# Zero-weight matmuls between the steps of an attention, and two of its quads taken pair by pair

## The chip, the cores and the metric

The kernel runs on the 8 cores of one Trainium2 chip, each core on its own, with no traffic between them. The metric is the device time of the slowest core, in microseconds (us), the lower the better.

## What is computed

The reference is a stack of eight residual layers on 4 sequences of 512 tokens with 128 features; two cores share a sequence and compute the same until the last layers. The change touches two of them, both attentions with 16 heads of 8 features:

```python
scores = einsum('bhqk', q, k) / sqrt(8);  probs = softmax(scores);  ctx = einsum(probs, v)
```

The first ("rope") turns q and k by position tables and has one level of 512 tokens. The second ("levels") runs the same softmax attention on four levels, the sequence subsampled to 64, 128, 256 and 512 tokens, and adds the levels up, each upsampled to the next. All other layers (a phase memory, four mixtures of experts, a time mix and a channel mix) are left as they are.

## The kernel before

A core holds the activations transposed, features on the 128 partitions and tokens along the free side. Both attentions are the function `attention`. Heads lie in a stack: the 16 heads are 4 *quads* (places along the free side) of 4 *groups* (32 partitions each). The work is cut into *steps*. A step of the 512-token level is one quad, one tile `t` of 128 keys and one *pair* of groups (`Step.pair`; its two `half`s are groups 2·pair and 2·pair+1). The order of steps is quad, then tile, then pair, so two steps in a row are the two pairs of the same quad and tile and cover all four groups. Rope has 32 steps, levels 44 (2, 2, 8 and 32).

Each step passes through four kinds of work:

- **maxima** (`peak_scores`, L1073, on TensorE): scores with queries down the partitions, 32 rows of the array for each half, then a `tensor_reduce` on VectorE for each half (`found`, L1356). The two PSUM banks for it, `PEAKS` and `PEAKS+1`, are single: the next step's half waits for the reduce of the last one. When all steps of a `Peaks` group are done, the maxima are split into a high and a low part (L1366, L1367), turned by TensorE (`peaks_turned`, L1086), copied by ScalarE (L1247) and added to the queries by GpSimd (L1440). `Peaks` groups have 8 steps (a whole quad) on the 512-token level, at most 4 on the others.
- **scores** (`scores`, L1104): transposed scores, now less their maximum. They wait for `peak_rows` of the step's group.
- **exp** on ScalarE (`exponentials`, L1255), 128 x 1024.
- **contexts** (`contexts`, L1123): values times probabilities. A matmul has 128 rows and 32 columns of the array, the columns of the output's group. Four of them go out together, one for each of the four groups, at four places of the array's columns.

TensorE's order is written out as *slots* from -7 to the number of steps. In slot `s` it issues: scores of step s+3 (`LAG`), the maxima that fall in the slot (`batches_in`), late picks of heads (levels, slots -5, -3, 0, 1, 8, 9, 16, 17: two full 128 x 128 matmuls of 512 columns in each, L1057 and L1058), a turning, averages (L1130) in some slots, and from slot 1 on half of the contexts of a pair of steps. The maxima run at least 7 slots ahead (`AHEAD`), spread evenly over the slots that are free. For rope before: all 8 steps of the first group in slot -7, then one step in each slot from -6 to 17. Turnings are in slots -6, 2, 10 and 18.

`k.keep_warm` (L98) is a filler that was there before: bf16 matmuls of an identity, 128 x 128 with 512 columns, whose output nobody reads. `attention` has 14 of them ahead of the picks, none in the slots.

Of the kernel before, what the change touches and what calls it, by code (L numbers as in the profile page):

```python
# [20 lines left out]
BF16 = mybir.dt.bfloat16  # L21
# [4 lines left out]
P = 128  # L26
# [749 lines left out]
FILLERS = 14  # L776

# [56 lines left out]
class Bank:  # L834


    def __init__(self, number, level, quads):
        self.number, self.level, self.quads = number, level, quads
        self.first_step = self.last_step = None

# [8 lines left out]
def attention_fills(k, pool, spread, picked):  # L849

    step, arrived = k.count_of("pool_step"), k.count_of("picks_in")
    for s in spread:
        last = pool.memset(s[:, :, :], 0.0)
    last.then_inc(step.sem, 1)
    pool.wait_ge(step.sem, step.at(1))
    for s in spread:
        for quad in range(QUADS):
            at = quad * P + (quad * HD + ROWS // 2) % ROWS
            pool.memset(s[:, :, at:at + P].rearrange("p t (g w) -> p t g w", w=ROWS)[:, :, :, 0:HD], 1.0)
    pool.tensor_copy(k.ident_r[:, :], k.ident_bf[:, :])  # L860
    pool.wait_ge(arrived.sem, arrived.at(2))
    pool.tensor_copy(k.picks[:, :, :, :, :].rearrange("p o q h w -> p (o q h w)"), picked[:, :])


def attention(k, bundles_of, x, natural, one_rows, rope=None, combine=None):
# [9 lines left out]

    banks, steps = [], []
    for level in levels:
# [6 lines left out]
        for first in range(0, len(blocks), by_quad):  # L884
            for n in range(first, first + by_quad, per_step):
                for pair in range(2):
                    bank = next(b for b in level_banks if blocks[n][0] in b.quads)
                    if bank.first_step is None:
                        bank.first_step = len(steps)
                    bank.last_step = len(steps)  # L890
                    steps.append(Step(level, pair, blocks[n:n + per_step], bank))
# [5 lines left out]
    for level in levels:  # L897
        own = [n for n, step in enumerate(steps) if step.level is level]
        together = min(2 * level.tiles if level.tiles == 4 else 4, len(own))
        for n in range(0, len(own), together):  # L900
            part = own[n:n + together]
            peaks.append(Peaks(len(peaks), [steps[m] for m in part], part[0], part[0]))
# [37 lines left out]
    with ExitStack() as st:  # L940
# [73 lines left out]
        with nc.Block() as block:  # L1014

            @block.tensor
            def _(pe):
# [10 lines left out]

                def projected(bundle, w):
# [78 lines left out]
                def contexts(step, part):  # L1108
# [5 lines left out]
                    assert step % 2 == 0 and steps[step + 1].blocks == blocks and steps[step + 1].bank is bank  # L1114
# [3 lines left out]
                    for i in range(first, first + several):  # L1118
                        quad, t = blocks[i]
                        at = quad // 2 * level.seq if level.in_one else 0  # L1120
                        for group in range(GROUPS):
                            values = level.spread[0:level.tile, t, quad * P + group * ROWS:quad * P + (group + 1) * ROWS]
                            last = pe.matmul(ps[group * ROWS:(group + 1) * ROWS, CONTEXT + bank.number % 2, at + columns.start:at + columns.stop], values,  # L1123
                                             probs[0:level.tile, (step + group // 2) % RINGS, group % 2, i * level.seq + columns.start:i * level.seq + columns.stop],
                                             start=(step == bank.first_step and part == 0 and i == 0), stop=True, skip_group_check=True)
# [302 lines left out]
            def _(pool):  # L1428
# [7 lines left out]
                for g in peaks:  # L1436
                    stack = g.level.queries[:, g.cut()[0], :]
                    pool.wait_ge(sig("rows_copied").sem, sig("rows_copied").at(g.number + 1))
                    rows = rows_in_sb[:, g.number % 2, 0:len(g.quads) * g.level.seq].rearrange("p (q n) -> p q n", n=g.level.seq)
# [229 lines left out]
def build(nc, args):  # L1669
    with ExitStack() as stack:  # L1670
# [79 lines left out]
        k.ident_r = k.sb("ident_r", [P, P], F32R, stack=room)  # L1750
        to_natural = k.sb("to_natural", [P, 4, P], stack=room)
# [203 lines left out]
```

## Time and profile before

| | us |
|---|---|
| median of 3 runs (lowest, highest) | 578.65 (578.08, 584.13) |
| the profiled execution | 574.25 |
| span of its slowest core (core 6) | 572.5 |
| spans of all its cores | 555.6 to 572.5 |
| outside the span | 1.75 |

The profile shows core 6 unless a row says otherwise. The rope attention's slots lie between about 133 and 219 us of the span, those of levels between about 293 and 419 us. TensorE's granted clock is given as a share of 2.4 GHz: 1.00 is 2.4 GHz and 0.50 is 1.2 GHz; a value between is a stretch with some of both. Matmuls of different places in the array run at the same time, and the ends of matmuls are modelled, so what is read here are distances from start to start.

### The profile page before, as it was taken

To read this page: it belongs to the slowest core of one execution; us is meant where nothing else is said; L and a number is where in the kernel's file an instruction comes from. 1 tells how busy PE (TensorE), PEld (TensorE's weight loads), DVE (VectorE), ACT (ScalarE), POOL (GpSimd) and SP (SyncE) were. 2 spreads that over 40 slices of the span, in tenths; PEclk is the share of its full clock that TensorE was granted. 3 is DMA by queue.
4 is the path that set the end of the run, shared out by engine and by line. 5 is a ranking of instruction groups with operands and counts; after the bars stand their busy time and mean duration, and the time that the engine had idled before them with its cause. 6 is when DMAs were issued, how large, how long until landed. Compare 5 with 4: busy or idle time off the path is not lost. (4 is left out here: it accounts for less than half of the span.)

```text
span 572.5 us, 6964 instructions; the slowest of 8 cores (555.6 to 572.5 us)
## 1 busy us (share of the span) xinstructions
PE 488.2 (85%) x2387; PEld 291.7 (51%) x2387; DVE 330.2 (58%) x611; ACT 270.4 (47%) x451; POOL 189.6 (33%) x165
## 2 busy tenths in 40 slices
PE   4758698988999998999889799989996989876797
PEld 2446366744433334677576443433354566533587
DVE  3771659747766302687356557434026699875567
ACT  3344555632355554555333337436434555542555
POOL 2470449830000000486201000000004589652065
PEclk9868979998555559999885558656588999996999
DMA  4720033010000000250200000000009455010065
GB/s 124 229 86 0 0 113 109 2 37 0 0 1 1 2 0 0 50 175 0 87 1 2 0 1 1 1 0 1 0 3 311 124 98 110 9 53 0 2 103 74
DMA packets 13682, 27.35 MB, mean 48 GB/s; under 512 B 1824, under 2 KB 4520, under 8 KB 13520
## 3 DMA queue, kind: packets, MB, share of 16 engines
q1 hardware_dynamic: 13648, 26.91, 18.2%
q8 instruction: 19, 0.31, 0.2%
q14 instruction: 15, 0.12, 0.1%
HBM read 26.69 MB, written 0.22 MB: 47 GB/s over the span
## 5 line engine op out<-in xcount | busy, mean ns | idle before, releaser
L1356 DVE TENSOR_REDUCE peak<-ps 128x1 f32<-128x512 f32 (+3 forms) x152 | 97.1, 679 | 57.1 <-PE ps L1073 57.0
L528 POOL TENSOR_TENSOR hl<-hw,hh 128x512 fp32r<-128x512 f32 (+1 forms) x76 | 105.3, 1407 | 49.4 <-ACT hh L430 49.4
L1255 ACT ACTIVATE probs<-ps 128x1024 f32<-128x1024 f32 (+1 forms) x76 | 76.8, 1011 | 75.6 <-PE ps L1104 75.5
L1073 PE MATMUL ps<-keys,queries 32*128 32x512 f32 (+3 forms) x192 | 77.1, 605 | 9.0 <-DVE peak L1356 7.6
L1123 PE MATMUL ps<-probs,spread 128*32 128x256 f32 (+2 forms) x640 | 73.5, 560 | 1.0 <-ACT keys L1229 1.0
L1440 POOL TENSOR_TENSOR queries<-queries,peak_rows 128x512 fp32r<-128x512 f32 (+1 forms) x12 | 14.7, 1221 | 166.6 <-ACT peak_rows L1247 166.6
L430 ACT ACTIVATE hh<-hw 128x512 fp32r<-128x512 f32 (+1 forms) x80 | 45.6, 570 | 48.1 <-DVE hw L493 46.8
L493 DVE TENSOR_TENSOR hw<-hw,row_ring 128x512 f32<-128x512 f32 (+1 forms) x60 | 58.9, 982 | 5.1 <-DMA row_ring<-expert_rows 3.1
L1104 PE MATMUL ps<-queries,keys 32*128 32x512 f32 (+3 forms) x192 | 59.3, 631 | 0.1
L481 DVE TENSOR_TENSOR hw<-sg,u_ps 128x512 f32<-128x512 f32 (+1 forms) x80 | 48.2, 607 | 10.6 <-PE u_ps L364 6.0
L1073 PEld LDWEIGHTS ps<-keys,queries 32*128 32x128 f32 (+1 forms) x192 | 34.8, 256 | 29.5 <-DVE peak L1356 26.6
L1104 PEld LDWEIGHTS ps<-queries,keys 32*128 32x128 f32 (+1 forms) x192 | 24.9, 273 | 47.5 <-issue 40.8
L410 ACT ACTIVATE sg<-g_ps 128x512 f32<-128x512 f32 (+1 forms) x80 | 42.1, 529 | 12.5 <-PE g_ps L364 11.8
L264 POOL TENSOR_TENSOR w_lo<-raw_weights,w_hi 128x768 fp32r<-128x768 f32 x13 | 23.8, 1835 | 58.7 <-DVE w_hi L251 57.5
L354 PE MATMUL g_ps<-x_hi,w_hi 128*128 128x512 f32 (+1 forms) x80 | 33.6, 419 | 5.6 <-issue 4.5
L378 PE MATMUL o_ps<-hl,w_hi 128*128 128x512 f32 (+1 forms) x80 | 30.8, 385 | 5.9 <-POOL hl L528 5.7
L1123 PEld LDWEIGHTS ps<-probs,spread 128*32 128x32 f32 (+1 forms) x640 | 16.4, 136 | 29.6 <-issue 27.0
L364 PE MATMUL g_ps<-x_lo,w_hi 128*128 128x512 f32 (+1 forms) x80 | 30.7, 384 | 0.2
L374 PE MATMUL o_ps<-hh,w_hi 128*128 128x512 f32 (+1 forms) x80 | 29.5, 369 | 0.9 <-ACT hh L430 0.9
L355 PE MATMUL g_ps<-x_hi,w_lo 128*128 128x512 f32 (+1 forms) x80 | 30.0, 375 | 0.0
L354 PE MATMUL u_ps<-x_hi,w_hi 128*128 128x512 f32 (+1 forms) x80 | 29.8, 373 | 0.0
L355 PE MATMUL u_ps<-x_hi,w_lo 128*128 128x512 f32 (+1 forms) x80 | 29.8, 373 | 0.0
(289 smaller groups left out, 790.4 us busy)
## 6 DMA issues: line engine op xcount, KB each, us to landing
row_ring<-expert_rows SPq DMA_DIRECT2D x37, 256.0 KB, 4.0
raw_weights<-in_mlp SPq DMA_DIRECT2D x20, 384.0 KB, 8.8
row_ring<-expert_rows SPq DMA_DIRECT2D x17, 128.0 KB, 4.4
mats_levels<-in_mats_levels SPq DMA_DIRECT2D x1, 1216.0 KB, 5.4
mats_mixing<-in_mats_mixing SPq DMA_DIRECT2D x1, 832.0 KB, 4.5
mats_first<-in_mats_first SPq DMA_DIRECT2D x1, 768.0 KB, 4.4
row_ring<-expert_rows SPq DMA_DIRECT2D x3, 192.0 KB, 4.2
picked_bf<-in_picks SPq DMA_DIRECT2D x1, 512.0 KB, 11.2
```

What stands on the lines that cost most here:

```text
L354: pe.matmul(at, weight(w_hi, j, which), hi[:, :], start=True, stop=False)
L355: pe.matmul(at, weight(w_lo, j, which), hi[:, :], start=False, stop=False)
L410: act.activation(sg[:, j % RING, :], g_ps[:, j % 2, 0:width], ACT.Silu).then_inc(sig("silu").sem, 1)
L430: act.activation(hh[:, j % RING, :], hw[:, j % RING, :], ACT.Copy).then_inc(sig("h_hi").sem, 1)
L481: dve.tensor_tensor(hw[:, slot, :], sg[:, slot, :], u_ps[:, j % 2, 0:width], ALU.mult).then_inc(sig("silu_up" if j < weights.routed else " ...
L493: dve.tensor_tensor(hw[:, slot, :], hw[:, slot, :], row, ALU.mult).then_inc(sig("weighted").sem, 1)
L528: pool.tensor_tensor(hl[:, slot, :], hw[:, slot, :], hh[:, slot, :].bitcast(F32), ALU.subtract).then_inc(sig("h_lo").sem, 1)
L1073: last = pe.matmul(ps[0:level.tile, PEAKS + half, i * level.seq:(i + 1) * level.seq], level.queries[rows, quad, level.at(t)], level.keys[r ...
L1104: last = pe.matmul(score_ps(step, half)[:, i * level.seq:(i + 1) * level.seq], level.keys[rows, quad, level.at(t)], level.queries[rows, qu ...
L1123: last = pe.matmul(ps[group * ROWS:(group + 1) * ROWS, CONTEXT + bank.number % 2, at + columns.start:at + columns.stop], values, probs[0:l ...
L1255: act.activation(probs[0:tile, step % RINGS, :, 0:used], ps[0:tile, at:at + 2, 0:used], ACT.Exp, scale=SOFTMAX_SCALE).then_inc(sig("probs" ...
L1356: dve.tensor_reduce(to, of, AX.X, ALU.max).then_inc(sig("peak_found").sem, 1)
```

## The change

1. **Fillers in the slots.** `keep_busy` issues matmuls with a stationary 128 x 128 bf16 tile of zeros and 512 moving columns into the context bank, adding zeros: 4 at the end of each slot from -6 to -1, 1 at the end of each slot from 0 on (not in the very last). In slots up to 0 it first waits for `values_by_act`. In rope's slot -7 there are 4 `keep_warm` fillers behind each step's maxima. GpSimd clears the tile of zeros once, in an earlier layer.
2. **Pair by pair.** In the last quad of the 512-token level, and in rope's first quad too, the steps are ordered pair 0 for all four tiles, then pair 1. Two steps in a row are then two tiles of the same pair, and the four context matmuls that go out together go to two groups, each twice.
3. **A group of maxima for each pair** in those quads: 4 steps for a `Peaks` group in place of 8. The rows that GpSimd adds are cut to the groups concerned.

By the planning code the maxima of rope then lie: 4 steps in slot -7, one in each of -6 to -3, two in each of -2 to 1, one in each of 2 to 9, one in each of 10, 12, 14 and 16, one in each of 18 to 21. Turnings: slots -6, -2, 2, 10, 18 and 22. In levels only the end changes: one each in slots 22, 24, 26 and 28 and in 30 to 33.

```diff
+WARM_FIRST = 4
+WARM = 1
+    pool.memset(k.zeros[:, :], 0.0)
+    def pair_by_pair(level, quad):
+        return level.tiles == 4 and (quad == QUADS - 1 or (rope is not None and quad == 0))
...
+            parts = [(n, pair) for n in range(first, first + by_quad, per_step) for pair in range(2)]
+            if pair_by_pair(level, blocks[first][0]):
+                parts.sort(key=lambda part: part[1])
...
-        together = min(2 * level.tiles if level.tiles == 4 else 4, len(own))
+            several = 2 * level.tiles if level.tiles == 4 and not pair_by_pair(level, steps[own[0]].blocks[0][0]) else 4
...
+                def keep_busy(slot, n):
+                    if slot <= 0:
+                        pe.wait_ge(sig("values_by_act").sem, sig("values_by_act").at(count))
+                    for _ in range(n):
+                        pe.matmul(ps[:, CONTEXT + banks_before(slot) % 2, :], k.zeros[:, :], k.ident_bf[:, :].unsqueeze(1).to_broadcast([P, BANK // P, P]),
+                                  start=False, stop=True, skip_group_check=True)
...
                     for i in range(first, first + several):
-                        quad, t = blocks[i]
-                        for group in range(GROUPS):
+                        for own, half in ((0, 0), (0, 1), (1, 0), (1, 1)):
+                            quad, t = steps[step + own].blocks[i]
+                            at, group = quad // 2 * level.seq if level.in_one else 0, steps[step + own].group(half)
...
-                    for batch in batches_in.get(slot, ()):
+                    for n, batch in enumerate(batches_in.get(slot, ())):
                         peak_scores(*batch)
+                        if rope and slot == start:
+                            k.keep_warm(pe, ps[:, CONTEXT + 1, :], WARM_FIRST)
...
+                    if start < slot < total:
+                        keep_busy(slot, WARM_FIRST if slot < 0 else WARM)
```

## Rows read from the trace of the kernel before

**Rows 1.** The page, span in 40 slices: TensorE busy and its granted clock.

```profile
PE   4758698988999998999889799989996989876797
PEclk9868979998555559999885558656588999996999
```

**Rows 2.** Windows, core 6: length, busy (count) of PE, PEld, DVE, ACT, POOL; PEclk.

```profile
199.00:211.00 12.00, 12.00 (x72) 3.28 (x70) 0.00 (x0) 7.14 (x7) 0.00 (x0) 0.50 0.00 1
347.40:358.40 11.00, 10.71 (x88) 4.50 (x84) 8.96 (x16) 8.40 (x11) 1.28 (x1) 1.00 0.01 1
```

**Rows 3.** Windows of core 6: a fall of the clock, a rise, ahead of a fall.

```profile
138.00:140.00 2.00, 1.71 (x4) 0.70 (x4) 1.84 (x3) 0.00 (x0) 0.00 (x0) 0.76 0.00 0
...
346.00:348.00 2.00, 1.95 (x15) 0.52 (x15) 1.29 (x2) 1.02 (x1) 0.00 (x0) 0.69 0.00 0
...
358.00:360.00 2.00, 0.82 (x4) 0.41 (x5) 1.29 (x2) 1.60 (x2) 0.00 (x0) 1.00 0.00 0
```

**Rows 4.** Timeline of rope's start: start, length, engine, line, what, count [idle before].

```profile
134.05 5.80 DVE L1356 TENSOR_REDUCE peak<-ps 128x1 f32<-128x512 f32 x9 [1.90 <-PE ps L1073]
...
145.50 0.18 DVE L1366 TENSOR_SCALAR peak_parts<-peak 128x16 fp32r<-128x16 f32 x1
...
158.05 1.08 PE L1123 MATMUL ps<-probs,spread 128*32 128x256 f32 x8
...
159.06 0.79 PE L1104 MATMUL ps<-queries,keys 32*128 32x512 f32 x2
...
159.79 1.11 PE L1086 MATMUL ps<-ident_r,peak_parts 128*128 128x128 f32 x4
```

**Rows 5.** PE timeline of rope, core 6, at 1.2 GHz.

```profile
173.69 0.79 PE L1104 MATMUL ps<-queries,keys 32*128 32x512 f32 x2
...
200.43 0.79 PE L1104 MATMUL ps<-queries,keys 32*128 32x512 f32 x2
...
202.16 0.79 PE L1104 MATMUL ps<-queries,keys 32*128 32x512 f32 x2
202.89 1.08 PE L1123 MATMUL ps<-probs,spread 128*32 128x256 f32 x8
...
213.42 2.08 PE L1130 MATMUL ps<-bank_sums,to_natural 128*128 128x256 f32 x4
```

**Rows 6.** Line 1123 from 200 to 206 us: min/median/max ns of one record.

```profile
L1123 PE MATMUL ps<-probs,spread x32: 634/634/635, 199.4 to 205.1; 128*32 128x256 f32 x32
```

**Rows 7.** PE timeline of core 6 at 2.4 GHz, two slots with maxima.

```profile
347.44 0.50 PE L1104 MATMUL ps<-queries,keys 32*128 32x512 f32 x2
...
350.36 0.50 PE L1104 MATMUL ps<-queries,keys 32*128 32x512 f32 x2
```

**Rows 8.** PE timeline of core 0 at 2.4 GHz, a slot without maxima.

```profile
390.10 0.64 PE L1123 MATMUL ps<-probs,spread 128*32 128x256 f32 x8
390.67 0.50 PE L1104 MATMUL ps<-queries,keys 32*128 32x512 f32 x2
391.10 0.64 PE L1123 MATMUL ps<-probs,spread 128*32 128x256 f32 x8
```

**Rows 9.** Timeline of core 6: fillers of the kernel before, at 2.4 GHz.

```profile
125.65 2.54 PE L98 MATMUL ps<-ident_bf 128*128 128x512 bf16 x11
```

**Rows 10.** Windows of core 6 at the start of levels.

```profile
292.60:296.00 3.40, 2.63 (x31) 2.22 (x30) 2.36 (x7) 1.04 (x6) 0.00 (x0) 1.00 0.00 0
296.00:298.00 2.00, 2.00 (x12) 1.82 (x11) 1.31 (x3) 0.38 (x1) 0.72 (x1) 0.51 0.00 0
```

**Rows 11.** PE timeline of levels: scores of step 0 (slot -3) and of step 12 (slot 9).

```profile
302.97 0.64 PE L1104 MATMUL ps<-queries,keys 32*64 32x64 f32 x8
...
342.94 0.79 PE L1104 MATMUL ps<-queries,keys 32*128 32x512 f32 x2
```

**Rows 12.** Windows with the exps alone (line 1255), steps 12 to 43: core 6, core 0.

```profile
343.80:415.50 71.70, 31.80 (x32) 0.64 0.00 1
343.80:400.10 56.30, 31.46 (x32) 0.93 0.00 1
```

More of the change, by code:

```diff
@@ L884, in attention @@
         for first in range(0, len(blocks), by_quad):
[L885 to L891, printed above, removed]
+            parts = [(n, pair) for n in range(first, first + by_quad, per_step) for pair in range(2)]
+            if pair_by_pair(level, blocks[first][0]):
+                parts.sort(key=lambda part: part[1])
+            for n, pair in parts:
+                bank = next(b for b in level_banks if blocks[n][0] in b.quads)
+                if bank.first_step is None:
+                    bank.first_step = len(steps)
+                bank.first_of_pair.setdefault(pair, len(steps))
+                bank.last_step = len(steps)
+                steps.append(Step(level, pair, blocks[n:n + per_step], bank))
     total = len(steps)
@@ L898, in attention @@
         own = [n for n, step in enumerate(steps) if step.level is level]
-        together = min(2 * level.tiles if level.tiles == 4 else 4, len(own))
-        for n in range(0, len(own), together):
-            part = own[n:n + together]
+        while own:
+            several = 2 * level.tiles if level.tiles == 4 and not pair_by_pair(level, steps[own[0]].blocks[0][0]) else 4
+            part, own = own[:several], own[several:]
             peaks.append(Peaks(len(peaks), [steps[m] for m in part], part[0], part[0]))
@@ L1113, in contexts @@
                         first, several, columns = 0, 1, slice(part * level.seq // 2, (part + 1) * level.seq // 2)
-                    assert step % 2 == 0 and steps[step + 1].blocks == blocks and steps[step + 1].bank is bank
+                    assert step % 2 == 0 and steps[step + 1].bank is bank
                     if step == bank.first_step and part == 0:
@@ L1118, in contexts @@
                     for i in range(first, first + several):
[L1119 to L1121 removed]
+                        for own, half in ((0, 0), (0, 1), (1, 0), (1, 1)):
+                            quad, t = steps[step + own].blocks[i]
+                            at, group = quad // 2 * level.seq if level.in_one else 0, steps[step + own].group(half)
                             values = level.spread[0:level.tile, t, quad * P + group * ROWS:quad * P + (group + 1) * ROWS]
                             last = pe.matmul(ps[group * ROWS:(group + 1) * ROWS, CONTEXT + bank.number % 2, at + columns.start:at + columns.stop], values,
[L1124 to L1125 removed]
+                                             probs[0:level.tile, (step + own) % RINGS, half, i * level.seq + columns.start:i * level.seq + columns.stop],
+                                             start=(step + own == bank.first_of_pair[steps[step + own].pair] and part == 0 and i == 0), stop=True, skip_group_check=True)
                     last.then_inc(sig("context_sums").sem, 1)
```

7 lines of the change are left out of this document (5 added, 2 removed).

## Prediction

> **What bounds it now.** First the page's slices [rows 1]: in the two attentions TensorE is busy nearly throughout, yet its clock stands at 0.5, 1.2 GHz. Windows sharpen that [rows 2]: in rope's end PE is busy 12.00 of 12.00 us at 1.2 GHz, while in levels the same kind of slot ran at 2.4 GHz. So these stretches are bound by TensorE's stream at the low clock, and "busy" does not by itself bring the high one. What does it cost? At 1.2 GHz a slot without maxima has 0.73 us of scores (202.16 to 202.89) [rows 5] and 1.01 us of contexts (158.05 to 159.06) [rows 4], 1.74 us. At 2.4 GHz the same slot takes 1.00 us (0.57 and 0.43) [rows 8]. With maxima, slots 9 to 21 of rope took 173.69 to 200.43, 2.06 us each with two turnings [rows 5], against 1.46 us at 2.4 GHz [rows 7]. That 1.46 is nearly VectorE's limit: nine reduces in 5.80 us are 0.64 each, two to a step [rows 4]. So a held clock is worth some 0.5 to 0.7 us a slot. How much comes of it hangs on what the change puts into the slots.
>
> **What the clock did before.** It fell at about 139 us, when for 5 us TensorE had only the maxima of slot -7, two matmuls for each 1.3 us of reducing [rows 3, 4]. It stayed low for all of rope's slots [rows 1]. In levels it stayed high with contexts, scores and maxima in each 1.46 us [rows 2], fell after a stretch with a pause (PE busy 0.82 of 2.00) [rows 3], and fell at the start, where maxima stand alone again [rows 10]. Thin work at 2.4 GHz loses the clock, and at 1.2 GHz even closely packed small tiles don't regain it.
>
> **Price of the parts.** A filler: eleven start to end in 2.54 us are 0.22 us each at 2.4 GHz [rows 9]; I take twice that, 0.43, at 1.2 GHz, where the trace has none. Contexts pair by pair: eight records of 0.634 us take 1.08 us [rows 4, 6], two rounds of four at a time, one for each group's columns. When four matmuls use only two places of columns, the rounds double: 1.01 becomes 1.87 us, and at 2.4 GHz 0.57 becomes 1.00. No row shows two at a time; below the bound is no gain at all from going two ways (3.4 us), above it nothing lost (1.01); I take the doubling, as the eight records go out four at a time and not all together. It hits 8 slots for each such quad: slots 1 to 8 and 25 to 32 of rope, 37 to 44 of levels. In a 1.2 GHz slot nothing hides it, PE being busy all the time [rows 2]. The clearing of the zeros on GpSimd lies in an earlier layer with nothing queued behind it that ends late, and is nothing; uncovered it would be under 1 us. `values_by_act`, which the new fillers await up to slot 0, was already awaited by the turning of slot -6; queued behind it are the next maxima and then VectorE, and it costs nothing unless ScalarE's four copies ran late. GpSimd's additions are for 64 rows in place of 128 in two more turnings, off the path.
>
> The Trainium skill's page "TensorEngine Tiling (Array Packing)", section "Tiling Modes" (Key Properties), says that changing the mode of tiling drains the engine, which speaks against a 128-column filler between 32-column contexts and 32-row scores. What rows give for such a change is the 0.15 us by which 1.01 exceeds two rounds of 0.43. With 0.15 more for each of some 67 fillers' places the sum below would be 10 us more; without it, as it stands. I take nothing, as the contexts already pay one change of mode in each slot, and leave 0 to 10 us for the range.
>
> **Rope, slot by slot.** (a) Slots -7 to 1. Before, 134.05 to 159.06, 25.0 us [rows 4]. Now the 8 steps of slots -7 to -3 go at about 1.5 us (the reduces' 1.3 and a little, as the next maxima come only behind 0.86 us of fillers), 12.1 us. The other 8 steps lie two to a slot in slots -2 to 1: 2.6 us of reduces, and between slots VectorE waits for fillers, scores and the first maxima: 3.4, 3.4 (and 0.3 of a turning), then 3.5 and 5.0 with the contexts pair by pair. Sum 27.7: +2.7. The first scores come some 6 us sooner, but the first contexts (slot 1) stand behind all 16 steps' maxima in either kernel, so nothing is won by that. (b) Here the clock decides. Slots 0 and 1 have one filler in 3 to 5 us bound by reduces, the kind of stretch that lost the clock at 139. I expect it to hold through the slots with four fillers to a step and fall between slots -1 and 1. (c) Slots 2 to 8, at 1.2 GHz: 0.73 + 1.87 + 0.43 = 3.03 each, 0.5 once where scores and maxima want the same rows, a turning of 1.05 (159.79 on) [rows 4]: 22.8 against 14.6 (159.06 to 173.69): +8.2. (d) Slots 9 to 21: 1.01 + 0.73 + 0.43 = 2.17, 13 times, and two turnings, 30.3, against 26.7: +3.6. The maxima no longer wait here, as PE is slower than VectorE. I take the clock to come back only in slots 18 to 21, where each slot has contexts, scores, maxima and a filler. (e) Slots 22 to 28, at 2.4 GHz: three of 0.57 + 0.43 + 0.25, four of 1.68 with the contexts pair by pair, a turning of 0.6: 11.1 against 12.1 (200.43 on, seven of 1.74): -1.0. (f) Slots 29 to 32: four of 1.25 and two averages of 1.06 (half of the 2.08 of 213.42) [rows 5], 7.1 against some 6.5: +0.6. Rope together: 2.7 + 8.2 + 3.6 - 1.0 + 0.6 = +14.1.
>
> **Levels.** (g) Its slot -7 has no fillers, and the clock had fallen just behind it [rows 10]. With the clock low, slots -6 to -1 get 24 fillers of 0.43, 10.3 us, of which reduces that were waited for anyway hide some 1.5: +8.8. Slots 0 to 8: nine of 0.43, 1 hidden: +3; the two picks of slots 8 and 9, behind which the clock rose before [rows 3], may act with the fillers a slot sooner: -1.3. So 10.5 us on the stretch that ends with slot 9 at 342.94 [rows 11]. (h) From there, core 6 took 71.7 us for 32 exps at a clock of 0.64, core 0 56.3 us at 0.93 [rows 12]. All at 2.4 GHz would be 54.5; fillers where no maxima cover them add 3, the pair-by-pair slots up to 40 add 2.5, renewed falls at the averages 3: 63. Slots 41 to 44 add 1. So -7.7.
>
> **Sum.** 14.1 + 10.5 - 7.7 = +16.9 us on the profiled execution's 574.25 (span 572.5 and 1.75 around it): 591.2. The median of the runs stands 4.4 above that execution, so 595.5; I say 596.
>
> **Rivals.** 1. *The clock doesn't come back in rope.* For it: from 159 to 217 us it never did, with PE always busy [rows 1]. Slots 22 to 28 then cost 19.7 (+7.6 in place of -1.0), 29 to 32 13.2 (+6.7 in place of +0.6): 14.7 more, 611. Chance 0.15. 2. *It comes back early*, by slot 12 of rope and for parts of levels' start: slots 12 to 21 take 14.4 in place of 22.8, levels' start 4 us less: 583. Chance 0.18. 3. *The holders hold throughout*, the case on the other side. Its place is slots -1 to 1 of rope: if one filler a slot keeps 2.4 GHz there, (a) is +0.9, (c) 7 of 1.85 and the turning, -0.8, (d) -7.5, and levels' start, halved in its streams, about -9, its rest -10: with (e) and (f) -26.8, 552. For it speaks that the stretch with 1.46 us slots held; against it that slots 0 and 1 are two to three times as long for hardly more work. Chance 0.12. The Trainium skill's page "TensorE: Matmul & The Clock Gate", section "Why this matters for your kernels", asks for no idle gaps between bursts of matmuls; by that rule alone these slots, whose gaps are short, would hold and this rival's time would come out. Rope's end, 12.00 of 12.00 busy at 1.2 GHz [rows 2], speaks against reading busy time so. 4. *Zeros don't hold the clock*: the change doesn't do what it says, everything stays or falls as before with all fillers and double rounds at 0.43 and 0.86: rope +35, levels +27, 640. Chance 0.05.
>
> **How the numbers follow.** My forecast has 0.50. The range from 568 to 616 takes in rivals 1 and 2, the drains and the spread of my own sum, and leaves out 3 and 4. A measurement tells about 1% (5.8 us) from no change. Faster by over 1%: rival 3 and a little of 2, 0.15; within 1%: most of 2 and my own low edge, 0.17; slower 0.68.
>
> **What would show it.** In the profile after: contexts x8 of slots 1 to 8 lasting about twice as long as now at the same clock; TensorE at 1.00 up to about 145 us and 0.50 behind it; 3.0 us between the scores of slots 2 to 8; a rise, if any, near slots 18 to 21; in levels 1.7 us of fillers behind each of slots -6 to -1 at 0.50. I am wrong if the clock stays at 1.00 through slots 0 and 1, or if the doubled rounds run four at a time after all.

## The result

The changed kernel took 590.85 us (median of 4 runs, 587.74 to 595.50) beside 578.37 us for the kernel before (4 runs, 576.86 to 584.13): 1.023 times as long, 95% interval 1.014 to 1.032. The forecast was 596 us, with a range of 568 to 616, and "slower" at 0.68. Size and sign came out; how they came about is another matter, as most of the terms below did not. Here and below, medians and ranges are of all executions, while ratios, intervals and times called undisturbed leave out those in which some cores ran longer at a lower granted clock (the profiled one of e3: 0.82 and 0.83 on its cores 1 and 0, 0.86 to 0.89 on the others).

The profiled execution took 590.28 us, its slowest core (core 3) 588.5 us of it, against 574.25 and 572.5. The mean of the eight spans went from 566.7 to 580.6 us.

The page of the kernel after, slices of the span, answers to [rows 1]:

```profile
PE   3977798989899998999898889989995889885797
...
PEclk9578889999659999999785556987999899986989
```

The clock now stands near full through most of rope (slices 10 to 15, counted from 1), with a dip of two slices (11 and 12), where it was at 0.5 for five (11 to 15). In levels (slices 21 on) the low part at the start is no shorter than it was (22 to 25, before 22 to 24), while the second one, slices 26 to 29 before, is mostly gone.

Windows of core 3 (length, busy time and count of PE, PEld, DVE, ACT, POOL, then the granted clock), which answer to [rows 2, 3]:

```profile
144.00:151.00 7.00, 6.38 (x26) 2.32 (x26) 5.85 (x11) 1.02 (x1) 0.98 (x1) 1.00 0.00 0
151.00:159.00 8.00, 7.22 (x21) 2.94 (x20) 3.41 (x6) 2.54 (x3) 1.26 (x1) 0.50 0.01 2
...
168.10:178.30 10.20, 10.20 (x43) 3.88 (x42) 3.86 (x6) 3.63 (x4) 1.26 (x1) 0.50 0.00 0
178.30:206.30 28.00, 27.70 (x224) 10.67 (x222) 16.96 (x30) 18.78 (x20) 2.54 (x2) 1.00 0.01 1
```

The clock falls at 151 us and is back at 178.3, for good. On the other cores it falls at 148.4 to 153.7 and is back at 169 to 178.

TensorE's timeline of core 3 (start, length, line, what) in rope: line 1045 are the fillers, 1092 maxima, 1123 scores, 1142 contexts.

```profile
142.85 1.04 PE L1045 MATMUL ps<-ident_bf,zeros 128*128 128x512 bf16 x4
143.82 0.49 PE L1092 MATMUL ps<-keys,queries 32*128 32x512 f32 x2
...
148.49 0.50 PE L1123 MATMUL ps<-queries,keys 32*128 32x512 f32 x2
...
150.01 1.09 PE L1092 MATMUL ps<-keys,queries 32*128 32x512 f32 x2 [0.53 <-DVE peak L1379]
...
151.95 1.93 PE L1045 MATMUL ps<-ident_bf,zeros 128*128 128x512 bf16 x4
153.81 0.79 PE L1123 MATMUL ps<-queries,keys 32*128 32x512 f32 x2
...
158.95 0.79 PE L1123 MATMUL ps<-queries,keys 32*128 32x512 f32 x2
...
162.26 0.61 PE L1045 MATMUL ps<-ident_bf,zeros 128*128 128x512 bf16 x1
162.80 0.79 PE L1123 MATMUL ps<-queries,keys 32*128 32x512 f32 x2
...
165.73 1.92 PE L1142 MATMUL ps<-probs,spread 128*32 128x256 f32 x8
167.59 0.61 PE L1045 MATMUL ps<-ident_bf,zeros 128*128 128x512 bf16 x1
168.13 0.79 PE L1123 MATMUL ps<-queries,keys 32*128 32x512 f32 x2
...
178.72 0.50 PE L1123 MATMUL ps<-queries,keys 32*128 32x512 f32 x2
...
179.16 1.06 PE L1142 MATMUL ps<-probs,spread 128*32 128x256 f32 x8
180.15 0.39 PE L1045 MATMUL ps<-ident_bf,zeros 128*128 128x512 bf16 x1
180.47 0.50 PE L1123 MATMUL ps<-queries,keys 32*128 32x512 f32 x2
...
186.03 0.50 PE L1123 MATMUL ps<-queries,keys 32*128 32x512 f32 x2
...
206.34 0.50 PE L1123 MATMUL ps<-queries,keys 32*128 32x512 f32 x2
```

From start to start, contexts pair by pair take 1.86 us at 1.2 GHz (165.73 to 167.59) and 0.99 at 2.4 GHz (179.16 to 180.15), against 1.01 and 0.57 before [rows 4, 8]. A single filler takes 0.54 us (162.26 to 162.80) or 0.32 (180.15 to 180.47), while four in a row at 2.4 GHz take 0.97, so 0.24 each (142.85 to 143.82).

Where the stages begin on core 3, from the timelines of VectorE and TensorE: the first maxima of rope and of levels, then fillers and maxima in levels' start, and the scores of its step 12. The first line answers to [rows 4], the last to [rows 11].

```profile
135.91 1.29 DVE L1379 TENSOR_REDUCE peak<-ps 128x1 f32<-128x512 f32 x2 [1.90 <-PE ps L1092]
...
300.71 0.75 DVE L1379 TENSOR_REDUCE peak<-ps 64x4 f32<-64x256 f32 x2 [1.66 <-PE ps L1092]
```

```profile
306.62 1.93 PE L1045 MATMUL ps<-ident_bf,zeros 128*128 128x512 bf16 x4
308.48 0.80 PE L1092 MATMUL ps<-keys,queries 32*128 32x256 f32 x4
...
361.89 0.79 PE L1123 MATMUL ps<-queries,keys 32*128 32x512 f32 x2
```

In levels' start the four fillers of a slot last 1.86 us (306.62 to 308.48), at the low clock, and the next maxima stand behind them. Windows with the exps alone, steps 12 to 43 of levels, on the cores 3 and 4, answer to [rows 12]:

```profile
362.80:430.00 67.20, 32.75 (x32) 0.90 0.00 1
...
348.20:414.40 66.20, 32.76 (x32) 0.92 0.00 1
```

The clock is at 0.90 to 0.92 now, and yet no core comes near the 56.3 us that core 0 of before took at 0.93: the eight take 66.2 to 67.3. What is in the slots, more than the clock, sets this stretch now.

**Where the time went.** Stages as means over the eight cores, worked out from the timelines (us). The rope columns are its first reduce to its exp 5, to exp 12, to exp 24, to its last contexts; those of levels are its first reduce to its exp 3, to exp 12, to its last contexts (exps counted from 0). The experiments of the next section stand in the same table.

| kernel | rope | parts | levels | parts |
|---|---|---|---|---|
| before | 84.4 | 26.3, 14.6, 25.0, 18.5 | 120.8 | 18.8, 31.7, 70.3 |
| after | 87.3 | 32.2, 16.7, 18.8, 19.5 | 131.9 | 25.0, 33.1, 73.8 |
| e1_fillers_only | 73.0 | 26.3, 11.6, 20.0, 15.0 | 125.4 | 24.5, 32.7, 68.2 |
| e2_pairs_only | 75.0 | 28.2, 14.7, 15.9, 16.2 | 123.2 | 18.8, 31.6, 72.7 |
| e4_hold_double | 80.3 | 28.5, 13.5, 18.8, 19.5 | 131.4 | 25.1, 32.6, 73.7 |
| e5_levels_from_9 | 73.0 | 26.3, 11.6, 20.0, 15.0 | 118.8 | 18.8, 31.7, 68.4 |
| e7_no_steady | 68.2 | 26.3, 10.3, 18.5, 13.1 | 124.4 | 18.8, 31.6, 74.0 |
| e8_first_quad_pairs | 72.2 | 28.3, 14.5, 17.8, 11.6 | 117.9 | 18.7, 31.7, 67.5 |
| e9_split_order | 70.6 | 27.0, 14.2, 17.8, 11.6 | 120.7 | 18.7, 31.6, 70.3 |
| e10_start_and_late | 68.2 | 26.3, 10.3, 18.5, 13.1 | 119.8 | 18.8, 31.6, 69.4 |
| e11_sparse | 74.2 | 26.3, 11.0, 19.9, 17.1 | 120.9 | 18.7, 31.6, 70.6 |

Of the 13.8 us by which the mean span grew, rope has 2.9 and levels 11.1.

### The profile page after: what moved, and what is told of

The parts are those of the page before. It is cut to its first block and busy times, and to the rows that moved or that the text cites. A ratio compares the mean times of both kernels' runs of the same rounds, so it can differ in the third digit from the quotient of the medians.

```text
span 588.5 us, 7300 instructions; the slowest of 8 cores (573.4 to 588.5 us)
## 1 busy us (share of the span) xinstructions
PE 507.5 (86%) x2539; PEld 299.5 (51%) x2539; DVE 331.9 (56%) x617; ACT 271.9 (46%) x454; POOL 193.4 (33%) x169
## 5 line engine op out<-in xcount | busy, mean ns | idle before, releaser
L1379 DVE TENSOR_REDUCE peak<-ps 128x1 f32<-128x512 f32 (+3 forms) x152 | 96.8, 679 | 84.9 <-PE ps L1092 84.4
L1464 POOL TENSOR_TENSOR queries<-queries,peak_rows 128x512 fp32r<-128x512 f32 (+2 forms) x15 | 18.4, 1228 | 192.6 <-ACT peak_rows L1270 192.6
L1142 PE MATMUL ps<-probs,spread 128*32 128x256 f32 (+2 forms) x640 | 66.9, 426 | 1.0 <-ACT keys L1252 1.0
L1092 PE MATMUL ps<-keys,queries 32*128 32x512 f32 (+3 forms) x192 | 58.8, 518 | 8.5 <-DVE peak L1379 8.1
L1045 PE MATMUL ps<-ident_bf,zeros 128*128 128x512 bf16 x124 | 51.8, 473 | 0.0
L410 ACT ACTIVATE sg<-g_ps 128x512 f32<-128x512 f32 (+1 forms) x80 | 42.1, 530 | 13.8 <-PE g_ps L364 13.0
L1123 PE MATMUL ps<-queries,keys 32*128 32x512 f32 (+3 forms) x192 | 45.1, 506 | 0.0
L1092 PEld LDWEIGHTS ps<-keys,queries 32*128 32x128 f32 (+1 forms) x192 | 27.4, 231 | 23.2 <-DVE peak L1379 21.1
L1045 PEld LDWEIGHTS ps<-ident_bf,zeros 128*128 128x128 bf16 x124 | 12.3, 109 | 42.2 <-issue 40.9
L1142 PEld LDWEIGHTS ps<-probs,spread 128*32 128x32 f32 (+1 forms) x640 | 19.8, 119 | 27.4 <-issue 19.5
L1123 PEld LDWEIGHTS ps<-queries,keys 32*128 32x128 f32 (+1 forms) x192 | 19.8, 228 | 25.0 <-issue 19.8
```

Of the source, the lines that this page charges most:

```text
L410: act.activation(sg[:, j % RING, :], g_ps[:, j % 2, 0:width], ACT.Silu).then_inc(sig("silu").sem, 1)
L1045: pe.matmul(ps[:, CONTEXT + banks_before(slot) % 2, :], k.zeros[:, :], k.ident_bf[:, :].unsqueeze(1).to_broadcast([P, BANK // P, P]), star ...
L1092: last = pe.matmul(ps[0:level.tile, PEAKS + half, i * level.seq:(i + 1) * level.seq], level.queries[rows, quad, level.at(t)], level.keys[r ...
L1123: last = pe.matmul(score_ps(step, half)[:, i * level.seq:(i + 1) * level.seq], level.keys[rows, quad, level.at(t)], level.queries[rows, qu ...
L1379: dve.tensor_reduce(to, of, AX.X, ALU.max).then_inc(sig("peak_found").sem, 1)
```

## The experiments

Twelve kernels. All but e9 are edits of the changed kernel; "no pairs" is e1's one line, the same in each of them. Ratios are to the kernel before on the same chip. e2, e3, e6 and e8 have one or two undisturbed times each and no interval; what they show is read from their stages.

**Which part does it?** e1 keeps the fillers and drops the pairs; e2 sets the fillers to none and keeps the pairs.

```diff
 # e1
-        return level.tiles == 4 and (quad == QUADS - 1 or (rope is not None and quad == 0))
+        return False
 # e2
-WARM_FIRST = 4
-WARM = 1
+WARM_FIRST = 0
+WARM = 0
...
-                    if slot <= 0:
+                    if n and slot <= 0:
```

> The changed kernel with the order of steps and the groups of maxima as before: fillers alone (in this rope all 8 first steps lie in slot -7 with 4 fillers each, one step in each of slots -6 to 17). My theory: the pair-by-pair order costs double context rounds and makes the slots -2 to 1 in which rope loses the clock; without it one step and a filler lie in each slot, 1.5 to 1.6 us, and rope holds 2.4 GHz from end to end: rope about 13 us shorter than in the kernel before (84 us from first reduce to last context). Levels stays longer by its start's fillers, about 6 us over the kernel before. Together 571, ratio about 0.985. Rival: the fillers are what costs and the pair-by-pair order is free (its rounds hidden or four at a time): then this kernel is about as slow as the changed one, 588 to 592.

Measured: 570.36 us (566.63 to 572.61, 4 runs; before 576.84), ratio 0.988, 0.982 to 0.994. The page's clock and two windows of core 0:

```profile
PEclk9579779999999999999867658878996999996999
```

```profile
140.00:170.00 30.00, 29.61 (x181) 11.07 (x181) 24.21 (x41) 13.36 (x14) 2.55 (x2) 1.00 0.00 1
170.00:200.00 30.00, 29.19 (x245) 10.33 (x241) 12.24 (x22) 21.35 (x23) 2.54 (x2) 1.00 0.01 1
```

The clock holds through all of rope on all eight cores, also where it fell before and after. So the fillers hold the clock (in slot -7 they multiply an identity, behind it zeros; what zeros do by themselves is read from e4), and the fillers alone are a gain of 11.4 us in rope. In levels they lose 6.7 at the start and win 2.1 later.

> The changed kernel without any of the new fillers: pair-by-pair order and its groups of maxima alone. My theory: at 1.2 GHz a slot's contexts go from 1.0 to 1.9 us in 8 slots each of rope's first and last quad and of levels' last: 24 times 0.86 is some 20 us, less where reduces hid PE in rope's start: 594 to 598, ratio about 1.03; rope stays at 1.2 GHz as before. Rival (the pair order is free, fillers cost): 573 to 580, a little faster by the earlier first scores.

Measured: 572.84 us (567.00 to 583.32, 5 runs; undisturbed 567.00 and 569.59; before 576.84). This is the run that upset the working: I expected a slower kernel and got one that is, if anything, faster. The page's clock, and TensorE's timeline of core 6:

```profile
PEclk9868979999559999999865559575797999996999
```

```profile
159.31 1.92 PE L1142 MATMUL ps<-probs,spread 128*32 128x256 f32 x8
161.17 0.79 PE L1123 MATMUL ps<-queries,keys 32*128 32x512 f32 x2
...
170.56 1.06 PE L1142 MATMUL ps<-probs,spread 128*32 128x256 f32 x8
171.54 0.49 PE L1123 MATMUL ps<-queries,keys 32*128 32x512 f32 x2
```

The clock falls at 135 to 141 us as in the kernel before, and is back at 165 to 172, without a single filler, and stays on all but one core (195 to 205 us on core 5); before it stayed low to the end of rope. Something in the first quad, taken pair by pair, brings it back. The doubled rounds cost what the forecast had (1.86 and 0.98 us).

**What is it in the pairs that brings the clock back?** e8 has no fillers and pairs in rope's first quad alone. e9 leaves the kernel before as it is (its order of steps, its maxima, its groups) but for the order of the context matmuls in rope's first quad: two groups with both halves of the queries in a slot, in place of four groups with one.

```diff
 # e8, besides no fillers
-        return level.tiles == 4 and (quad == QUADS - 1 or (rope is not None and quad == 0))
+        return level.tiles == 4 and rope is not None and quad == 0
 # e9, on the kernel before
-                        for group in range(GROUPS):
+                        places = [(group, columns, part == 0) for group in range(GROUPS)]
+                        if rope and step < 8:
+                            halves = (slice(0, level.seq // 2), slice(level.seq // 2, level.seq))
+                            places = [(2 * part + g, halves[c], c == 0) for c in range(2) for g in range(2)]
+                        for group, columns, opens in places:
...
-                                             start=(step == bank.first_step and part == 0 and i == 0), stop=True, skip_group_check=True)
+                                             start=(step == bank.first_step and opens and i == 0), stop=True, skip_group_check=True)
```

> No new fillers; pair-by-pair order and its two groups of maxima in rope's first quad alone. In the kernel with pairs alone rope's clock rose at 165 to 172 us, in slots 4 to 7, without a filler. Theory that the doubled rounds of the first quad are what raises it: it rises here too, and rope's last quad, now with four at a time at 2.4 GHz, takes 12 to 13 us in place of 15.6: rope 71 to 72 us, levels as before, 566 to 568. Rival: the rise hangs on how the maxima are spread (two steps in slots -2 to 1, later none in slots 22 to 31) and the clock is lost again once four go out together without maxima: rope 75 to 80 us.

Measured: 563.95 us (558.80 to 578.47, 5 runs; undisturbed 558.80; before 576.43). The clock is low from 134 to 139 us until 165 to 170 on every core, then high to rope's end; rope 72.2 us. Windows of core 0:

```profile
138.00:168.00 30.00, 27.21 (x78) 12.49 (x80) 20.60 (x37) 8.70 (x10) 3.77 (x3) 0.50 0.00 1
168.00:200.00 32.00, 31.10 (x270) 12.16 (x266) 18.88 (x33) 23.98 (x26) 2.55 (x2) 1.00 0.01 1
```

> The kernel before, with one thing changed: in rope's first quad a slot's four context matmuls go to two groups with both halves of the queries, in place of four groups with one half. No fillers, the order of steps, the maxima and their groups as before. Theory: it is contexts going out two at a time that bring TensorE's clock back. Then the eight records of slots 1 to 8 take 1.9 us in place of 1.0, the clock rises to 1.00 between 163 and 178 us and stays, exps 12 to 24 take 18 to 19 us (25.0 before) and the tail 11.6 to 13 (18.5): rope 72 to 76 against 84.4, and the run 570 to 575 where the kernel before has 577. Rival: the rise came from the other maxima (two steps in each of slots -2 to 1, groups of four) or from the order of the steps. Then the clock stays at 0.50 through rope, the eight doubled slots cost up to 6.8 us more, rope is 87 to 91 and the run 580 to 583.

Measured: 561.50 us (559.68 to 579.84, 4 runs; before 576.52), ratio 0.974, 0.969 to 0.978. That is 8 us below what I expected: rope takes 70.6 us where I had 72 to 76. Core 0, timeline and windows:

```profile
158.20 1.92 PE L1127 MATMUL ps<-probs,spread 128*32 128x256 f32 x8
160.05 0.79 PE L1104 MATMUL ps<-queries,keys 32*128 32x512 f32 x2
...
170.12 1.06 PE L1127 MATMUL ps<-probs,spread 128*32 128x256 f32 x8
171.10 0.50 PE L1104 MATMUL ps<-queries,keys 32*128 32x512 f32 x2
```

```profile
140.00:166.00 26.00, 24.89 (x73) 11.11 (x72) 18.37 (x32) 8.32 (x9) 2.53 (x2) 0.50 0.00 1
167.00:200.00 33.00, 32.10 (x282) 12.59 (x282) 18.58 (x32) 25.97 (x28) 2.56 (x2) 1.00 0.00 1
```

The contexts of eight slots take 1.85 us in place of 1.01 at the low clock, and the clock is at 1.00 from 165.3 to 168.1 us on, on all eight cores. The rival (other maxima, or the order of the steps) is out, as neither is changed here. It was the contexts going out two at a time: the stretch with the doubled rounds is 0.3 us longer than before, as the clock is back within it (to exp 12, 40.9 us before and 41.2 now), and behind it 14.1 us are saved (exp 12 to the end of rope, 43.5 and 29.4). Why packed rounds of four, which kept TensorE as busy [rows 2], don't do it, these runs don't say.

**Where do the fillers pay?** e3 has no pairs and fillers in rope alone; e5 and e6 have no pairs, and in levels fillers from slot 9 or from slot 0 on; e7 has no pairs and fillers in rope's slots up to 1 alone.

```diff
 # e3
-                    if start < slot < total:
+                    if rope and start < slot < total:
 # e5
+                    if (start if rope else 8) < slot < total:
 # e6
+                    if (start if rope else -1) < slot < total:
 # e7
+                    if rope and start < slot < 2:
```

> Fillers in rope alone, with the steps in the order of before; levels is the kernel before's to the instruction. My theory: rope holds 2.4 GHz and gains 10 to 13 us, levels gains and loses nothing: 566 to 569, ratio 0.98. Rival (fillers in a slot cost what they are and bring nothing): 578 plus 31 times 0.2 to 0.4: 584 to 590.

Measured: 572.85 us (564.21 to 578.41, 4 runs; undisturbed 564.21; before 576.84). The median is 4 us above the upper end of what I expected and the one undisturbed time 2 us below the lower end, so the time says little. In the profiled execution the granted clock stood at 0.81 on cores 0 and 1 from 126 us to rope's end; on cores 2 to 7 rope takes 73.0 us, as in e1. The start of levels takes 18.8 and 31.6, as before.

> Order of steps as before; all fillers in rope, in levels only from slot 9 on (none in slots -6 to 8). My theory: in levels the fillers up to slot 8 never pay, since the clock is low there and stays low or falls again, and cost the 6 to 7 us by which that stretch grew in the kernel with fillers alone; those from slot 9 on shorten the slowest cores' rest to 68 us as there: 563 to 565, ratio 0.976. Rival: the early fillers bring the clock back sooner for the rest, and without them the rest is as uneven as before (61 to 78 us): 568 to 572.

Measured: 564.78 us (560.64 to 572.28, 5 runs; before 576.43), ratio 0.976, 0.971 to 0.982. The start of levels costs nothing more (18.8 and 31.7), the rest is 68.4 and alike on all cores (67.7 to 70.4, before 61.4 to 77.9). The window of core 0 with the exps alone, steps 12 to 43:

```profile
331.90:394.90 63.00, 32.74 (x32) 0.94 0.00 1
```

> As the last, but levels' fillers start at slot 0: one a slot, only the 24 of slots -6 to -1 are gone. My theory: nearly all of the early cost is these 24 (24 times 0.54 less what reduces hide), so this kernel is within 1.5 us of the one with fillers from slot 9. Rival: the single fillers of slots 0 to 8 matter as much (9 times 0.54, 5 us more than the last kernel).

Measured: 573.90 us (564.51 to 580.48, 6 runs; undisturbed 564.51; before 576.43). On cores 0 to 3 the stretch from exp 3 to exp 12 takes 34.0 to 35.7 us against 31.6 (on the other four 35.1 to 35.8): nine more fillers at the low clock, 2.4 to 4.1 us, and the clock is back no sooner. The expectation, no more than 1.5 us from e5, missed by these.

> Order of steps as before, fillers in rope's slots -7 to 1 alone, none behind, none in levels. If the single filler of each later slot is what holds the clock, rope falls to 1.2 GHz soon after slot 2 and takes 80 us or more (578 in all). If contexts, scores and maxima hold it by themselves once it is high, the later fillers only cost their 0.33 us where VectorE doesn't hide them, and rope takes 66 to 68 us: 564 with levels as before. I lean to the second (0.6): in levels before, slots of this kind held the clock for 13 to 37 us.

Measured: 566.50 us (561.48 to 574.37, 4 runs; before 576.43), ratio 0.983, 0.979 to 0.987. Windows of core 0 and, the last, of core 1:

```profile
140.00:160.00 20.00, 19.89 (x85) 7.43 (x84) 16.04 (x28) 4.77 (x6) 1.27 (x1) 1.00 0.00 1
160.00:180.00 20.00, 19.46 (x165) 7.91 (x165) 17.37 (x31) 14.33 (x16) 2.56 (x2) 1.00 0.00 1
180.00:200.00 20.00, 19.30 (x181) 7.79 (x182) 5.48 (x10) 16.08 (x17) 1.27 (x1) 1.00 0.01 2
```

```profile
182.80:203.30 20.50, 20.46 (x121) 6.60 (x122) 0.00 (x0) 11.55 (x12) 1.26 (x1) 0.50 0.01 2
```

Six cores do rope in 66.0 us with the clock held to the end, though no filler stands behind slot 1: seven less than with all fillers. The other two lose the clock at 182.8 and 185.2 us, where the maxima end, and take 74.7. The steady fillers cost 7.0 us on every core, to spare two of them a fall that costs 8.7; on such a core the two are within 1.7 us, and the slowest core sets the time.

**Was it the fall in the double slots that ate the gain?** e4 is the changed kernel with four more fillers between the two steps' maxima of rope's slots -2 to 1, and four in place of one behind slots 0 and 1.

```diff
+                        if rope and slot > start and len(batches_in[slot]) > 1 and n == 0:
+                            keep_busy(slot, WARM_FIRST)
...
-                        keep_busy(slot, WARM_FIRST if slot < 0 else WARM)
+                        keep_busy(slot, WARM_FIRST if slot < (2 if rope else 0) else WARM)
```

> The changed kernel with more fillers in rope where the clock fell: 4 also between the two steps' maxima of slots -2 to 1, and 4 rather than 1 behind slots 0 and 1. My theory that rope loses the clock there because these slots are thin: it now stays at 1.00 through to the end of rope, slots 2 to 8 take about 1.8 us in place of up to 3.0, the extra fillers cost some 3 us in reduce-bound slots: rope 3 to 5 us shorter than in the changed kernel, 586 to 588. Rival: the clock falls whatever fills the slots, and the fillers at 1.2 GHz add 24 times up to 0.43: 595 to 600.

Measured: 581.69 us (579.99 to 591.32, 8 runs; before 576.84), ratio 1.009, 1.005 to 1.013, 4 us below what I expected. A window of core 0:

```profile
160.00:180.00 20.00, 19.96 (x147) 8.27 (x145) 13.01 (x24) 10.52 (x12) 2.21 (x2) 1.00 0.00 1
```

The clock holds throughout on all cores, and rope takes 80.3 us: 7.0 less than in the changed kernel, and still 7.3 more than e1, without pairs. All that e4 adds to the changed kernel are fillers that multiply zeros, so this is the run that shows that zeros hold the clock. And the fall is half of the loss between 73.0 and 87.3; the other half is the doubled rounds, the crowded start and the extra fillers at the high clock.

**Towards a better kernel.** e10 has no pairs, fillers up to slot 1 of rope and from slot 9 of levels. e11 is e10 with a filler in every fourth slot of rope from 4 on as well and only every second slot in levels. e12 is e10 without fillers in levels, and the two-group order of e9 in the first two of the four quads of its 512-level.

```diff
 # e10
-                    if start < slot < total:
+                    if (start < slot < 2) if rope else (8 < slot < total):
 # e11
+                    if (start < slot < 2 or 2 < slot < total and slot % 4 == 0) if rope else (8 < slot < total and slot % 2 == 0):
 # e12, besides e7's fillers
+                        if not rope and 12 <= step < 28:
...
+                            places = [(2 * part + g, halves[c], c == 0) for c in range(2) for g in range(2)]
```

> No pairs; fillers in rope's slots up to 1 alone, in levels from slot 9 on. Theory (fillers pay only where the clock would fall, and late in levels they steady it): rope as without the later fillers, 66 to 68 us as a mean of the cores, levels 118 to 121; the run 557 to 560. Rival: with nothing behind slot 1 a core or two lose the clock near 183 us, rope 74.7 there, and if that core is the slowest the run is 564 to 566, no better than with all of rope's fillers.

Measured: 557.59 us (555.65 to 562.62, 6 runs; before 576.52), ratio 0.969, 0.965 to 0.973: the lowest median of all, 33 us under the changed kernel. Six cores do rope in 66.0 us; two lose the clock at 182 to 184 us and take 74.7, and one of these two is the slowest of the chip (554.8 us). Both halves of the expectation came true, and the time is that of the first.

> As the run with fillers up to rope's slot 1 and from levels' slot 9, but rope also has one filler in every fourth slot from 4 on (seven), and levels only one in every second slot from 10. Theory (a filler costs 0.33 us at 2.4 GHz and a few of them are enough against a fall near 183): rope 67.5 to 69 on every core, none with 74.7; levels 115 to 120, as half of the fillers saves up to 6 us but some falls come back; the run 555 to 559. Rival: sparse fillers hold nothing, the falls come as without any: rope 74.7 on one or two cores and levels up to 128 on the slowest; the run 562 to 568.

Measured: 568.32 us (565.81 to 579.92, 6 runs; before 576.52), ratio 0.984, 0.980 to 0.989. The rival has it: five cores lose the clock at 185.5 to 187.6 us and take 77.1 to 78.7 in rope, the other three 68.4. Two of eight cores fell in e7 and in e10 and five here, each in one profiled execution: thin fillers did not hold the clock, and where it falls they cost more. In levels three of the cores go up to 129.

> Rope as in the run with fillers up to its slot 1 (66 us on most cores, 74.7 on one or two). Levels without any filler; in the first two of the four quads of its 512-level (slots 13 to 28) a slot's four context matmuls go to two groups with both halves of the queries, in place of four groups with one. Theory (two at a time brings the clock back and holds it): behind slot 13 the clock falls for less than 10 us in all up to slot 28; the doubled rounds cost up to 0.43 us in each of 16 slots at 2.4 GHz, part of it under VectorE's maxima. From exp 12 to the end of levels 66 to 70 us on all cores, none over 72 (without fillers and doubling 67 to 78); the run 555 to 559. Rival: it does so only in rope, where it stood ahead of other work; in levels the falls stay, each doubled slot costs 0.85 us in them, and the stretch takes 74 to 84 us; the run 563 to 572.

Measured: 566.59 us (561.01 to 586.11, 7 runs; undisturbed 561.01, 562.53 and 566.63; before 579.33), ratio 0.976, 0.968 to 0.983, above what I expected. Its rope can't be read against the others: in the profiled execution the granted clock stood at 0.81 where it stands at 1.00 elsewhere, from some 75 us to rope's end or to a fall ahead of it. Its levels can. Windows with the exps alone, steps 12 to 43, on the cores 0 and 3, and behind them those of e7, which has nothing in levels, on the same two cores:

```profile
334.80:395.80 61.00, 32.39 (x32) 0.94 0.00 1
...
342.80:404.40 61.60, 32.36 (x32) 0.93 0.00 1
```

```profile
328.00:400.70 72.70, 32.72 (x32) 0.64 0.00 1
...
326.00:388.90 62.90, 32.37 (x32) 0.81 0.00 1
```

From exp 12 to the end of levels all eight cores take 65.1 to 65.9 us, where e7 takes 67.0 to 78.0 and e10, with fillers, 67.7 to 70.5. Behind the rise the clock is low for 3.4 to 6.8 us in all until the last slots. Contexts two at a time hold the clock in levels too, for less than fillers do.

## Why the prediction came out, and which of its steps did not

The sum was made on the slowest core; so is this comparison, core 6 before against core 3 after, from start to start.

| step | predicted | measured | from, to |
|---|---|---|---|
| (a) rope, slots -7 to 1 | +2.7 | +7.2 | 25.0 to 32.2 (135.91 to 168.13) |
| (c) slots 2 to 8 | +8.2 | +3.3 | 14.6 to 17.9 (168.13 to 186.03) |
| (d) slots 9 to 21 | +3.6 | -6.4 | 26.7 to 20.3 (186.03 to 206.34) |
| (e), (f) slots 22 to 32 | -0.4 | 0.0 | 18.7 to 18.6 (206.34 to 224.96) |
| (g) levels to slot 9 | +10.5 | +11.6 | 49.6 to 61.2 (300.71 to 361.89) |
| (h) levels from there | -7.7 | -3.9 | 78.8 to 74.9 (361.89 to 436.80) |
| other layers | 0 | +4.3 | 1.9 ahead of rope, 1.5 between, 1.0 behind |

The measured span grew by 16.0 us, the sum said 16.9. That closeness is partly luck: rope came out at +4.0 in place of +14.1, levels at +7.7 in place of +2.8, and other layers, which the change leaves alone but for clearing the zeros, gave 4.3; rope's start alone, 130.5 to 135.1 us on the eight cores of before, differs by that much from core to core. Over the means of the cores rope is +2.9 and levels +11.1. The last term, 4.4 us from the profiled execution to the median, was there in the execution of before and not in that of after (590.28 beside 590.85); without it the forecast would have been 591 to 592.

**The step that failed is (b), with (d) behind it.** (b) let the clock fall between slots -1 and 1 and (d) had it back "only in slots 18 to 21". It fell in slot -2 (151.0 us) and was back at the end of slot 4 (178.3 us), on the earliest, core 4, in slot 3 (169.1 us). The reason that I gave for the return was a slot with contexts, scores, maxima and a filler together. e2 and e8 came back with no filler at all, and e9 with nothing but the doubled rounds. I had booked "contexts pair by pair" as a cost only (it is one: 1.86 and 0.99 us as forecast) and had argued from [rows 2] that closely packed small tiles don't bring the clock back at 1.2 GHz; that holds for rounds of four and not for rounds of two. The 10 us of (d) and the 4.9 of (c) come of this: slots 5 to 8 took 1.83 us each (178.72 to 186.03) where (c) had 3.03.

**(a) was too small** by 4.5 us. The slots up to -3 took 12.6 us to the scores of slot -2 (148.49), with 12.1 forecast. The four double slots took 5.3, 5.1, 3.9 and 5.3 us (148.49, 153.81, 158.95, 162.80, 168.13) with 3.4, 3.7, 3.5 and 5.0 forecast. Most of the difference, 3.3 us, lies in the first two: the fall came there, so the four fillers of each last 1.86 us where 0.86 was counted, ahead of the maxima.

**(e) and (f) came out with the help of a slip.** "Contexts pair by pair" was to hit slots 25 to 32, but (f) has four slots of 1.25 us and not of 1.68, which leaves out 1.7 us; with them the two terms would have said +1.3, against 0.0 measured.

**The filler's price was too small.** 0.22 and 0.43 us hold within a row of fillers (0.24 at 2.4 GHz). A single filler between contexts and scores takes 0.32 and 0.54. The Trainium skill's page "TensorEngine Tiling (Array Packing)", section "Tiling Modes" (Key Properties), says that a change of tiling mode drains the engine. I took nothing for it, and 0.15 as the far end; the runs show 0.10 at 2.4 GHz and 0.11 at 1.2, which agrees with the page, and "the contexts already pay one" was wrong. For the forecast's 67 places that is 7 us, about half of it in levels (an estimate; no run separates it from the rest of the 4.9 us by which they came out above the forecast).

**(g) was right on the core compared**, within 1.1 us, and by its mechanism: e5, which leaves these fillers out, starts levels as before (18.8 and 31.7 us), and e1, which has them, doesn't (24.5 and 32.7). On core 3 the clock stayed low from 304.6 to 362.6 us, as (g) had it. On the seven other cores it rose between, for 7 to 14 us in all, and fell again before slot 9; as a mean of the cores the stretch grew by 7.6 us (50.5 to 58.1), 3 less than the forecast.

**(h) was too hopeful.** The exps took 67.2 us where I had 63, though the clock stood at 0.90, near the 0.93 of core 0 before. e1 has 68.2 for the stretch to the end of levels, the changed kernel 73.8: the pairs in the last quad cost 5.6 us, where I had 2.5 and 1. Of these, 4.7 lie behind exp 36, where the doubled rounds are; the rest lies ahead of them, where the clock of the changed kernel was low for 10 to 14 us and that of e1 for 3 to 14. And the gain was counted from the slowest core of before (78.8), whose clock happened to be the worst of eight; from the mean of before (70.3) even e1, without pairs, gains only 2.1.

**Rivals.** The second (back by slot 12 of rope) is what rope did, at +3 to +4 us; its 583 fell short because (a), the fillers and levels cost more. The third (the clock holds throughout) is e1's rope: its place, the slots -1 to 1, was named rightly, and with the maxima one step to a slot the clock held there. The Trainium skill's page "TensorE: Matmul & The Clock Gate", section "Why this matters for your kernels", asks for no long idle gaps between bursts of matmuls. By that rule the double slots would have held (the prediction drew the same from it), and they didn't: up to the fall at 151.0 TensorE's one idle gap in them was 0.53 us (at 150.01). With e4's fillers in the gaps the clock held. Yet a gap of this size doesn't decide it either, as e1 held through one (core 0, line 1105 is a turning):

```profile
185.72 0.66 PE L1105 MATMUL ps<-ident_r,peak_parts 128*128 128x128 f32 x4 [0.52 <-DVE peak_parts L1390]
```

Rope's end in e7 speaks against reading busy time in place of gaps: core 1 lost the clock at 182.8 and stayed at 0.50 with 20.46 of 20.50 us busy. The fourth (zeros don't hold) is out by e4. The range from 568 to 616 had room for the second, but neither for the third nor the fourth.

What stays open: why rounds of two bring the clock back and rounds of four don't; and why, with no filler behind slot 1, two cores of eight lose it at 182 to 185 us and the others not.

## What to carry to other kernels

Where a clock can be lost, change the stretch that loses it before paying for holders all along: fillers at rope's start alone brought 18 us of its 84 on six of the eight cores, and one more in each later slot gave 7 of them back. Price a filler by a row in which it stands alone between the tilings of its neighbours, and two changes together by a run of each alone: here the fillers alone were a gain, the pairs alone at least no loss, and the two together a loss. And take the base of a per-core sum from the mean of the cores or name its luck, when a clock that flips makes the cores differ by 16 us in one stage.

## What the runs showed of the hardware that was not expected

- Contexts of 128 rows by 32 columns that go out two at a time bring TensorE from 1.2 back to 2.4 GHz (e2, e8, e9: on all 8 cores, at 165 to 172 us, within the first five of eight such slots) and hold it in levels (e12: 61.0 to 61.6 us for 32 exps against 62.9 to 72.7). Four at a time did not do so in the kernel before, in 59 us of rope (158 to 217). The doubled rounds cost 0.85 us a slot at 1.2 GHz and 0.42 at 2.4.
- Full-width matmuls on a stationary tile of zeros hold the clock (e4, which adds nothing else to the changed kernel: 1.00 through all of rope on all eight cores, where the changed kernel falls at 148.4 to 153.7 us).
- A bf16 filler of 512 columns takes 0.24 us in a row of four, 0.32 alone among tiled matmuls at 2.4 GHz and 0.54 at 1.2.
- The granted clock has a third value in these records, 0.81: in e12 it took the place of 1.00 on all eight cores from 44 us on (core 0), to between 194 and 205. It need not hold for a whole die (cores 0 to 3 are one): in e3 cores 0 and 1 had it from 126 to 279 us, cores 2 and 3 did not, and in the kernel before only cores 4 and 5 had it, from 127 us to their fall at 137 and 139.
